# A transformer layer and a graph layer on eight cores: the order of SyncE's transfers, three moved steps at the end of a stretch, and who makes the low parts of the turned probabilities

**Profiler page.** One profiled execution on the slowest core, in us unless ns is written; L12 is line 12 of the kernel. 1 busy time (PEld: TensorE's weight loads), 2 busy tenths in 40 slices (PEclk: granted clock), 3 DMA queues, 4 the chain that ended last, 5 costly groups with the idle time before them and its releaser, 6 DMA issues.

```text
span 350.5 us, 10622 instructions; the slowest of 8 cores (344.7 to 350.5 us)
## 1 busy us (share of the span) xinstructions
PE 331.5 (95%) x4239; PEld 312.1 (89%) x4239; DVE 258.0 (74%) x706; ACT 225.8 (64%) x591; POOL 211.0 (60%) x241
## 2 busy tenths in 40 slices
PE   8989999999999998999989997999989994999996
PEld 8979998999999997889979997999978993999885
DVE  4787878788689867897598957888677764568673
ACT  2588877777976675667755577458756564565430
POOL 2174865756499454984848846687548844565331
PEclk9999999999999999999989999899999997899999
DMA  6939400000001376444654456542753430000103
GB/s 177 286 113 232 159 2 2 2 3 4 2 2 32 96 241 199 131 120 123 181 182 122 123 161 191 191 122 75 250 160 120 122 122 0 2 2 3 62 0 120
DMA packets 26072, 37.12 MB, mean 106 GB/s; under 512 B 2332, under 2 KB 17704, under 8 KB 26024
## 3 DMA queue, kind: packets, MB, share of 16 engines
q1 hardware_dynamic: 25864, 35.93, 33.6%
q0 software_dynamic: 160, 0.52, 0.9%
HBM read 21.24 MB, written 15.20 MB: 104 GB/s over the span
## 4 chain that ended last, share of the span: by engine, by line
PE 52%; DVE 15%; DMA 12%; SPq 8%; ACT 5%; issue 4%; POOL 2%; DVEq 0%; ACTq 0%; POOLq 0%
PE dense L1063 20%; PE dense L1007 15%; PE probT L1170 7%; DMA prob_aside<-stage 6%; PE score L1149 4%; DMA h_aside<-h_blocks 4%; SPq L365 4%; DMA xr<-L_gnn_Wv 3%; DVE logit L859 2%; PE dense L1316 2%; SPq L349 1%; PE probT L1131 1%; DVE xr L783 1%; DVE pT_lo L799 1%; DVE hT_lo L772 1%
## 5 line engine op out<-in xcount | busy, mean ns | idle before, releaser
L486 POOL TENSOR_TENSOR prob<-prob,rtotal 128x512 f32<-128x512 f32 x64 | 65.6, 1041 | 40.8 <-DVE rtotal L791 40.7
L655 ACT ACTIVATE prob<-logit,low 128x256 f32<-128x256 f32 x128 | 63.9, 502 | 20.1 <-DVE low L859 19.5
L1007 PE MATMUL dense<-hT_hi,wq_hi 64*128 64x256 f32 x208 | 59.6, 287 | 7.2 <-DVE qk L760 6.9
L1007 PE MATMUL dense<-hT_hi,wk_hi 64*128 64x256 f32 x208 | 59.7, 287 | 0.0
L1007 PE MATMUL dense<-hT_lo,wk_hi 64*128 64x256 f32 x208 | 59.0, 283 | 0.0
L1007 PE MATMUL dense<-hT_hi,wk_lo 64*128 64x256 f32 x208 | 58.9, 283 | 0.0
L1007 PE MATMUL dense<-hT_lo,wq_hi 64*128 64x256 f32 x208 | 58.9, 283 | 0.0
L1007 PE MATMUL dense<-hT_hi,wq_lo 64*128 64x256 f32 x208 | 58.9, 283 | 0.0
L859 DVE CUSTOM_DVE_ANT_0 logit<-score,mask 128x256 f32<-128x256 f32 x128 | 47.4, 418 | 8.0 <-PE score L1149 7.9
L592 ACT ACTIVATE orest<-probT 64x256 f32<-64x256 f32 x64 | 24.3, 380 | 39.9 <-PE probT L1170 39.0
L445 POOL TENSOR_TENSOR oT_lo<-omain,oT_hi 128x256 fp32r<-128x256 f32 x32 | 24.1, 754 | 40.3 <-ACT oT_hi L596 40.3
(11 more groups left out here) (205 smaller groups left out, 1167.8 us busy)
## 6 DMA issues: line engine op xcount, KB each, us to landing
prob_aside<-stage SPq DMA_DIRECT2D x68, 128.0 KB, 2.4
stage<-prob_aside SPq DMA_DIRECT2D x17, 512.0 KB, 3.6
xr<-x SPq DMA_DIRECT2D x7, 512.0 KB, 5.5
out<-xr SPq DMA_DIRECT2D x7, 512.0 KB, 5.1
h_aside<-h_blocks SPq DMA_DIRECT2D x16, 128.0 KB, 3.6
h<-h_aside SPq DMA_DIRECT2D x4, 512.0 KB, 4.0
stage<-L_gnn_Wq SPq DMA_DIRECT2D x4, 256.0 KB, 5.5
stage<-L_gnn_Wk SPq DMA_DIRECT2D x4, 256.0 KB, 6.0
```

The lines of the kernel that those rows point to most:

```text
L486: pool.tensor_tensor(prob[:, e, :, :, :], prob[:, e, :, :, :], rtotal[:, e * NT:(e + 1) * NT].unsqueeze(1).unsqueeze(3).to_broadcast((P, N ...
L655: act.activation(prob[:, e, :, t, :], logit[:, e, t, :].rearrange("p (m n) -> p m n", m=NT), ACT.Exp, bias=low[:, k:k + 1], scale=-1.0, ac ...
L1007: mm = pe.matmul(accs[part][:, 0:N], (wq, wk)[part][s][own, k, cols(c)], hT_of(n // PAIRS)[m][own, k, :], start=(phase == 0 and k == 0 and ...
```

**Starting point.**

| what | value |
|---|---|
| profiled execution | 352.63 us |
| its span, slowest core (0) / fastest core (5) | 350.5 us / 344.7 us |
| mean granted TensorE clock of core 0 / core 5 | 0.981 / 0.995 |
| busy: TensorE, VectorE, ScalarE, GpSimd | 331.5, 258.0, 225.8, 211.0 us |
| low part of turned probabilities (stage), VectorE, x18 | median 806 ns, 684 to 1745 |
| the same, GpSimd, x16 | median 1301 ns, 1290 to 1698 |
| `prob_aside<-stage`, 4 transfers of 128 KB each step | median 2.4 us from issue to landing |

**Computes.**

```python
# x (64, 256, 512), adj (256, 256) of zeros and ones, weights 512x512, 8 heads of 64, float32
h = relu(layernorm(x))
q, k, v = h @ Wq + bq, h @ Wk + bk, h @ Wv + bv          # split into 8 heads
scores = q @ k.T / 8 + (1 - adj) * -1e9                   # per head
x = x + softmax(scores) @ v @ Wo + bo
h = relu(layernorm(x))
x = x + (adj @ h) @ W1 + b1
```

**Change tried.** SyncE's two procedures are each cut in two, "aside" and "back", and the loop puts other work between the halves. In steps 28 and 29 some work of ScalarE, VectorE, GpSimd and TensorE changes places. VectorE makes both low parts of turned probabilities, GpSimd none.

```diff
 # SyncE, inside the loop over g
+                by_blocks = c == 3 and FIRST_BY_BLOCKS <= i + 2 < NB
+                if by_dma(g):
+                    probabilities_aside(g)
                 if c == 0 and i >= 3:
                     store_out(i - 3)
+                if by_blocks:
+                    blocks_aside(i + 2)
                 if by_dma(g):
-                    turn_probabilities(g)
-                if c == 3 and FIRST_BY_BLOCKS <= i + 2 < NB:
-                    turn_blocks(i + 2)
+                    probabilities_back(g)
+                if by_blocks:
+                    blocks_back(i + 2)
 # GpSimd
-                if by_dma(g - 2) and g - 2 in attended_in(g):
-                    pT_lo_of_turned(g - 2, 1)
                 for e in range(2):
                     pool.wait_ge(rtotal_ready, g * 2 + e + 1)
...
+                if g == LAST_BY_DMA + 1:
+                    oT_lo(LAST_BY_DMA - 1)          # was the last of the step
 # ScalarE, after orest_of
+                if g == LAST_BY_DMA + 1:
+                    for e in range(2):
+                        pT_hi_of_turned(LAST_BY_DMA, e)
                 if g + 2 <= LAST and not short(g):
                     hi_of_both("qk", g + 2)
+                if g == LAST_BY_DMA + 1:
+                    oT_hi(LAST_BY_DMA - 1)          # both were behind h2_hi
 # VectorE
                 row_sums(g, 0)
+                if g - 2 in attended_in(g):
+                    pT_lo_of_turned(g - 2, 1)
...
-                if 1 <= g and g + 2 <= LAST and not short(g):
-                    drain_both("qk", g + 2)
                 if g == LAST_BY_DMA + 1:
                     for e in range(2):
                         pT_lo_of_turned(LAST_BY_DMA, e)
+                if 1 <= g and g + 2 <= LAST and not short(g):
+                    drain_both("qk", g + 2)
 # TensorE
-                if not by_dma(g - 1):
+                behind = g == LAST_BY_DMA + 2
+                if not by_dma(g - 1) and not behind:
                     turn(g - 1)
                 scores(g)
                 qk_phase(g + 2, 0, ALL_K)
+                if behind:
+                    turn(g - 1)
```

More of the change, by code:

```diff
@@ L343, in store_out, with blocks_aside @@
                 sp.dma_start(out[b].rearrange("(t p) d -> p t d", p=P), xr[:, b % RING, :, :]).then_inc(x_stored[b % RING], 16)
-            def turn_blocks(n):
+            def blocks_aside(n):
                 sp.wait_ge(h_blocks_ready, (n - FIRST_BY_BLOCKS + 1) * NT)
@@ L350, in turn_blocks, with blocks_back, probabilities_aside @@
                                  h_blocks[a * QUAD:(a + 1) * QUAD, :, :, :, :].rearrange("p q k t j -> p q (k t j)")).then_inc(h_aside_ready, 16)
+            def blocks_back(n):
                 sp.wait_ge(h_aside_ready, (n - FIRST_BY_BLOCKS + 1) * QUADS * 16)
                 sp.dma_start(h_turned.rearrange("p a k t j -> p (a k t j)"), h_aside.rearrange("q r a x -> (q r) (a x)")).then_inc(h_turned_ready, 16)
-            def turn_probabilities(g):
+            def probabilities_aside(g):
                 k = dma_index(g)
-                aside = prob_aside[k % 2]
                 if k == 0:
@@ L364, in turn_probabilities, with probabilities_back @@
                 for a in range(QUADS):
-                    sp.dma_start(aside[:, :, a, :].rearrange("q r x -> r q x"),
+                    sp.dma_start(prob_aside[k % 2, :, :, a, :].rearrange("q r x -> r q x"),
                                  prob_blocks[a * QUAD:(a + 1) * QUAD, :, :, :, :].rearrange("p q e c j -> p q (e c j)")).then_inc(prob_aside_ready, 16)
+            def probabilities_back(g):
+                k = dma_index(g)
                 sp.wait_ge(prob_aside_ready, (k + 1) * QUADS * 16)
@@ L370, in turn_probabilities @@
                     sp.wait_ge(pT_ready, g * 2)
-                sp.dma_start(turned_home(g).rearrange("p a e c j -> p (a e c j)"), aside.rearrange("q r a x -> (q r) (a x)")).then_inc(prob_turned_ready, 16)
+                sp.dma_start(turned_home(g).rearrange("p a e c j -> p (a e c j)"),
+                             prob_aside[k % 2].rearrange("q r a x -> (q r) (a x)")).then_inc(prob_turned_ready, 16)
             load_w_after("wo", "wq")
@@ L517, in _ @@
                         shifts(mv2, rs2, rs2_ready, nm2, nm2_ready, i - 1, range(NT))
-                if g == LAST_BY_DMA + 1:
-                    oT_lo(LAST_BY_DMA - 1)
             oT_lo(LAST - 1)
@@ L688, in _ @@
                     weight_hi("w1", W1_HI_STEPS.index(g))
[L689 to L692, removed]
                 if c == 3 and FIRST_BY_BLOCKS <= i + 2 < NB:
```

**Outcome.** New time over old: 0.956, so faster.

The kernel takes 339.06 us (median of 4 runs, 338.01 to 339.79) against 355.02 us before (4 runs, 352.5 to 355.62). The ratio is 0.956, with a 95% interval of 0.950 to 0.962: it is 4.4% faster. The ratios here and in the experiments compare undisturbed executions only, while the medians also count a few slower ones (one of the kernel before took 376.97 us).

The account below looks back on a forecast made before the run. TensorE was taken to bound the kernel, busy for 95% of the span. The terms 3.5 + 1.6 + 2 + 5 - 1.5 gave 10.6 us of gain, or 344 us, range 338 to 350.

Parts of the forecast that it names:

- The end of the stretch: TensorE's waits for step 27's low parts (3.5 us) and omain (1.6 us) go; 2 of 3 us lost clock come back.
- The four steps with a late drain: Four TensorE waits for VectorE's drain of q and k, 6.9 us: probabilities' transfers done 3 to 5 us earlier, 5 us counted.
- The charge of 1.5 us: New waits charged for VectorE's 16 more differences, about 12 us of work, mostly where it waits for GpSimd's probabilities.
- The feared way to a slower kernel: Second difference behind the row sums: attention waits some 0.8 us in 16 steps, 13 us, clock falls; 357 us; slower: 0.04.

**Why the prediction was right, and too small by a third.**

The forecast was 344 us with a range of 338 to 350; the kernel took 339.06 us against 355.02 us. The direction and the two mechanisms were right; the sizes of some terms were not. The gain was 16.0 us where 10.6 were forecast.

**The main cause.** TensorE waited at two places, once per batch element for VectorE's drain of q and k and once at the end of the stretch of transfers (step 28), and these waits went, independently of each other, and with them the stretches at half clock behind them. With SyncE's new order alone the kernel took 346.5 us, with the moved work of the last steps alone 346.5 us, both against 353.5 us of the kernel before; both together 338.8 us, the same within noise as the whole change (339.1 us).

**The end of the stretch: forecast 3.5 + 1.6 + 2 = 7.1 us; measured 7.15 us.** Before, TensorE stood 3.5 us for the low parts of step 27's probabilities, because ScalarE made their high parts only behind q, k and h2, and 1.6 us for omain. With the high parts right behind orest and the turn of step 28 behind a phase of q and k, the two steps fell from 27.65 to 20.5 us (median core). The clock's share was measured by itself: with 31 matmuls of no use in the 3.5 us gap the granted clock stayed at 1.00 (2.4 GHz) instead of falling to 0.50 (1.2 GHz) after it, and the two steps took 25.3 us though the late data came as late as before. That is 2.4 us of clock, 2.7 without the 0.3 us by which the fillers delayed the attention; the remaining 4.5 to 4.8 us are the waits. A core whose clock happened to hold through the same waits, without fillers, took 24.97 us for the two steps, 2.2 us less than core 0 before (27.22 us). The Trainium skill, page "TensorE: Matmul & The Clock Gate", section "Terms", puts the price of a throttled stretch at its length times the missing share of the clock. Core 0 had 6.8 us at half there, which would be 3.4 us; it paid 2.2 us (27.2 - 25.3, and 0.3 for the fillers' delay). TensorE stood idle for 1.6 us of the stretch anyway; with that taken off, the same rule would give an estimate of 2.6 us. The measured price is below both.

**The four steps with a late drain: forecast 5 of 6.9 us; measured 5.6 us (median core).** VectorE stood before its transpose until the probabilities' transfers had landed behind a store and behind the h blocks' own round trip: 7.9 us in four stops before, none after (core 0). The forecast had the transfers done 3 to 5 us earlier; they landed 3.8 us earlier (6.9 us after the first scores of the next step before the change and 3.1 us after it, medians over the eight cores). The drain waits of TensorE fell from 6.9 to 2.3 us, 4.6 us. What the forecast left out here is the clock: two of the four steps on core 0 took 13.6 us and two 12.4 to 12.5 us, all four now 11.4 us, and the 1.1 us between the two sorts is the half clock. The window of a slow one has a mean clock of 0.87, its like after 1.00. On the three cores whose clock held in all four steps these became 3.7 to 4.3 us shorter, so the waits alone were worth less than the 5 us forecast, and the clock made up for it: 6.5 us on core 0. And the trace before the change was a mild case: in the four traced kernels with SyncE's old order (before, the moved work alone, the low parts alone, the matmuls of no use) the four steps took 51.2, 53.1, 52.7 and 52.6 us by the median core, and in the three with the new order 45.6 us each. The forecast had priced the clock at the end of the stretch only. The store's place alone brought the four steps from 51.2 to 46.65 us (the kernel to 349.3 us against 355.2 us), the h blocks' earlier start the rest, to 45.6 us. That transfers of one queue are started in the order of their issue is what the Trainium skill states ("DMA: Bandwidth & Descriptors", section "Queues, rings and completion order": each DMA engine consumes a ring's descriptors in their order); the trace fits it: the four issues took 3.4 us behind a store and 1.9 us ahead of one (medians of 32), and landed later behind it.

**The charge of 1.5 us for VectorE's 16 added differences: too high.** With this move alone the kernel took 355.0 us against 353.5 us (ratio 0.9996 to 1.007), so some charge is possible. In the whole change it is nothing: 0.9575 without the move, 0.956 with it. TensorE does wait 1.6 us for them, 0.4 us at the longest, but it waited 1.3 us for GpSimd's in the kernel without the move. The feared way to a slower kernel, 0.8 us in each of 16 steps, did not come, as much of the added work stands where VectorE else waited for exponentials: those waits fell from 6.8 us without the move to 4.2 us with it. The forecast had put it where VectorE waits for GpSimd's probabilities, but those waits stayed (11.8 us without the move, 12.1 us with it).

**The metric is the slowest core, and the sample.** On the median core the two places give 12.8 us: the forecast's 10.6, the 1.5 us not charged, and 0.7 us more. Before, the cores lost the clock at other places and for longer or shorter: five of them had 13.65 us at half in all (the last microseconds of the span apart) and spans of 349.0 to 350.5 us, the three others 3.4 to 10.2 us at half and spans of 344.7 to 347.7 us. After, the spans lay between 335.5 and 338.0 us at full clock, and most of the difference arises in the first steps: step 4's scores start at 48.2 to 50.7 us. Over 13 executions of the kernel before, the slowest core took on average 351.15 us and the median core 349.13 us; after, over 4, 337.18 and 335.86 us. So the slowest gains 14.0 us and the median one 13.3 us. Most of the 2 us that are left to 16 is the sample of before: 355.0 us in its first runs, 353.5 and 355.2 us beside the experiments.

So of the 5.4 us by which the forecast fell short, 1.5 us are the charge that did not come due, 0.7 us lie in the two places on the median core and 0.5 us outside them, 0.7 us are what the slowest core gains more than the median one, and 2 us are not of any step of the forecast. The term of the sum that left something out is the clock's: 2 us for one place, where core 0 paid 2.2 us there and 2.2 us more behind two of the drain waits. That the four steps came out near the 5 us all the same, with less from the waits and a share of clock that was not in the sum, was luck.

**What to carry to other kernels.**

Where TensorE is busy for 95% of the time, price a wait as its length plus what the clock loses behind it, and look at all cores: here the five slowest were those that had been at half clock the longest. An engine that issues transfers in program order should first issue what another engine waits for, and put stores that nobody waits for, and waits for landings, behind it. Before moving work from one engine to another, check with the chain of waits whether either is what TensorE waits for; here that move was worth nothing.

**What the runs showed of the hardware.**

- A gap of 3.5 us in TensorE's work was followed by a stretch at 0.50 on all eight cores of the kernel before, of 3.4 to 10.2 us; with the gap filled, steps 28 and 29 took 25.3 us on all eight. It is not certain to come: in the four kernels traced with this gap, 31 of 32 cores fell and one held 1.00 (24.97 us for the two steps).
- The drain waits had the same effect at times: of 31 waits of 1.6 to 2.8 us before, seven were followed by a stretch at 0.50. The length of the wait alone did not decide it: with a wait of 1.7 us in each, step 18 took 13.6 us on core 0 and 12.5 us on core 5.
- With no wait over 0.7 us from 110 us to the last steps, all eight cores held 0.999 to 1.000 for the whole kernel, with TensorE 97% busy on the slowest core.
- VectorE's difference of two SBUF tensors took 684 ns (median) in the kernel after and up to 1745 ns beside GpSimd's differences in the kernel before; two of them took 2.71 us while GpSimd ran h_lo and oT_lo, and 1.29 us without. The Trainium skill, "GPSIMD Engine Reference", section "Key points", says that GpSimd shares its SBUF interfaces with VectorE and that VectorE's instructions with two SBUF inputs contend for them; the trace agrees, with one thing to add: it is not always VectorE that is slowed. All 34 such differences took 668 to 692 ns in the kernel after, in which GpSimd makes none of them; 16 of these began 0.2 us before GpSimd's product with 1/sum, took no longer than the rest, and it was the product that took 1.41 us instead of 1.04 us.

```profile
L810 DVE TENSOR_TENSOR pT_lo<-stage,pT_hi x34: 668/684/692, 128.9 to 281.2; 128x512 fp32r<-128x512 f32 x34
```
